# Turning the first layer's attention weights: 32x32 blocks on the vector engine and 16 small transfers in place of TensorE transposes

## The chip, the cores and the metric

One core of one Trainium2 chip. The metric is the time of the program on the device in microseconds (us), measured on whole executions; the profile is one further execution, recorded by the hardware profiler.

## What is computed

Two graph layers over 128 graphs of 128 nodes with 256 features (all float32). The first is a single-head graph attention with a residual, the second an eight-head attention weighted by the adjacency, with an output projection, a residual and a layer norm.

```python
# layer 0
feat_proj = feats @ fc_w.T + fc_b
logits = q + swapaxes(k)                    # q, k: one number per node
masked = logits + (1.0 - adj_mat) * NEG_INF
masked = where(masked >= 0, masked, 0.01 * masked)
atten = softmax(masked)                     # 128 x 128 per graph
x = einsum('bnm,bmh->bnh', atten, feat_proj) + feats
# layer 1, eight heads of 32
q, k, v = (x @ W.T + b split into heads)
logits = q k^T / sqrt(32) + log(clip(adj, 1e-8))
out = softmax(logits) @ v
out = layer_norm(x + out @ Wo.T + bo) * gamma + beta
```

## The kernel before

The 128 graphs go in 32 groups of four (`G = 4`, `T = 32`). Layer 1 handles a group in two pairs, p = 0 and p = 1. Each engine has its own hand-written order: a start (`enter`), 28 slots t = 6..33 (`iteration`), and an end (`leave`). In slot t several groups are at work at once: t-1 gets its first projection (`project_x`), t-2 its first-layer softmax, t-3 its aggregation and K projection, t-4 its Q and V projections and its scores, t-5 its second attention. So what moves from group t-2's place to group t-3's happens one slot later for the same group.

The first layer's attention weights `atten` come from GpSimd with the target node on the partitions (`normalise_atten`, L1367). The aggregation needs them the other way round. Before, TensorE transposes the four graphs into a PSUM bank (`transpose_atten`, L385, bank use "ET"), and ScalarE copies the bank to `attenT` (`copy_attenT`, L728). `aggregate(u, c)` (L395) then makes half c of the features: 32 matmuls of 32 columns of weights by 128, in groups of four side by side. VectorE adds bias and input to each half (`make_x1T`, L1060).

The order on TensorE in a slot, around the change: `attend(t-5, 0)` (L482 and L490), `aggregate(t-3, 1)` (L395), `scores(t-4, 0)` (L436), two `project_x` with `values` between them, `project_out(t-5, 0)` (L507 and L514), `project_x` 2, `transpose_shifts(t-4, 0)` (L442), `project_x` 3, `transpose_atten(t-2)` (L385), `shifted_scores(t-4, 0)` (L449 and L455), `attend(t-5, 1)`, `aggregate(t-2, 0)`, `scores(t-4, 1)`, `values`, and the K projection.

Three waits on TensorE matter. `shifted_scores` waits for `shiftsT`, which VectorE makes in `spread_shiftsT` (L1082) behind `mean_variance` (L1110, L1114). `scores` overwrites the four banks `s_ps` that `exp_scores` on ScalarE (L766, four instructions) reads, and so waits for all four. `aggregate` waits for `attenT`:

```python
at_least(pe, exp_ready, R * m)            # in scores
dve.wait_ge(y_filled, m + 1)              # in mean_variance, L1110
pe.wait_ge(drained["ET"], u.n + 1)        # in aggregate
```

The two banks `f_ps[0]` and `f_ps[1]` serve the projections, the aggregation and the transposes in turn; `BANK_USES` writes the turns out, and each `fill` waits until the use before it has been drained. All DMAs are issued by SyncE (SP), in its own order.

Of the kernel before, what the change touches and what calls it, by code (L numbers as in the profile page):

```python
# [7 lines left out]
B, N, D = 128, 128, 256  # L8
H = 8
DK = D // H  # L10
P = 128
C = D // P
R = P // DK
G = 4
# [15 lines left out]


BANK_USES = [
    [("kb", 2), ("Q1", 4), ("fp0", 1), ("fp1", 1), ("fp3", 1), ("AG0", 2), ("K1", 3)],
    [("Q0", 4), ("AG1", 3), ("V0", 4), ("fp2", 1), ("ET", 2), ("V1", 4), ("K0", 3)],
]
LEADING_USES = [
# [6 lines left out]
]  # L43
FIRST_GRAPH = {3: 3}
TRAILING_USES = [
    [("Q1", T - 2), ("K1", T - 1), ("Q1", T - 1)],
    [("Q0", T - 2), ("AG1", T - 1), ("V0", T - 2), ("V1", T - 2), ("K0", T - 1), ("Q0", T - 1), ("V0", T - 1), ("V1", T - 1)],
]
WHERE = {name: (b, place, lag) for b, uses in enumerate(BANK_USES) for place, (name, lag) in enumerate(uses)}


@dataclass(frozen=True)
# [18 lines left out]
def gat_then_attention(nc, xT, adj, adjT, fc_w, fc_wT, vectors, qk_b, wT, row_vectors, out):  # L71
    with ExitStack() as ctx:
        def sb(name, *shape):
            return ctx.enter_context(nc.sbuf_tensor(name, [P, *shape], F32))
# [11 lines left out]
        def sem(name):  # L86
            return ctx.enter_context(nc.semaphore(name))
# [21 lines left out]
        xT_in = [sb(f"xT_in{i}", C, G, N) for i in range(3)]  # L109
        xT_parts = [halves_of("xT0", C, G, N), halves_of("xT1", C, G, N)]  # L110
        adj_in, adjT_in = sb("adj_in", G, N), sb("adjT_in", G, N)
        mask, adj_clip = sb("mask", G, N), sb("adj_clip", G, N)
        fp = [sb("fp0", G, D + 2), sb("fp1", G, D + 2)]
        q_eff = sb("q_eff", G)
# [39 lines left out]
        weights_hi, weights_split = sem("weights_hi"), sem("weights_split")  # L154
        xT_loaded = [sem(f"xT_loaded{i}") for i in range(3)]
        adj_loaded, adjT_loaded = sem("adj_loaded"), sem("adjT_loaded")
        filled = {name: sem(f"filled_{name}") for name in WHERE}
        drained = {name: sem(f"drained_{name}") for name in WHERE}
        xT_hi_ready, xT_split = sem("xT_hi_ready"), sem("xT_split")
# [76 lines left out]
        def lives(k, first=0):  # L236

            return first <= k < T
# [15 lines left out]
        def _(sp):  # L254
# [9 lines left out]
            def load_adjT(u):  # L264
                at_least(sp, clip_ready, u.n)
                sp.dma_start(adjT_in[:, :, :], adjT[u.n]).then_inc(adjT_loaded, 16)

            def store(k, p):
                if is_last(k) and p == PAIRS - 1:
                    for s in range(S):  # L270
                        sp.wait_ge(last_out[s], 1)
                        sp.dma_start(out_g[k.n, p][:, s], out_sb[p][:, s, :]).then_inc(out_stored[p], 16)
                    return
                sp.wait_ge(out_ready, nth(k, p) + 1)
                sp.dma_start(out_g[k.n, p], out_sb[p][:, :, :]).then_inc(out_stored[p], 16)
# [23 lines left out]
            def iteration(t):  # L299
                if lives(t, 2):  # L300
                    load_adj(Group(t))
                if lives(t, 3):
                    load_xT(Group(t))
                if lives(t - 6):
                    store(Group(t - 6), 1)
                if lives(t - 3, 1):
                    load_adjT(Group(t - 3))
                if lives(t - 5):
                    store(Group(t - 5), 0)

# [20 lines left out]
        def _(pe):  # L331
# [49 lines left out]
            def transpose_atten(u):  # L381
                bank = fill("ET", u)
                pe.wait_ge(atten_ready, u.n + 1)
                for g in range(G):
                    last = tr(bank[:, g * N:(g + 1) * N], atten[:, g, :], ident[:, :])  # L385
                has_filled(last, "ET")

            def aggregate(u, c):

                bank = fill(f"AG{c}", u)  # L390
                pe.wait_ge(drained["ET"], u.n + 1)
                for g in range(G):
                    for r in range(R):
                        f0 = c * P + r * DK
                        last = mm(bank[r * DK:(r + 1) * DK, g * N:(g + 1) * N], fp[u.parity][:, g, f0:f0 + DK],  # L395
                                  attenT[:, g, :], start=True, stop=True)
                has_filled(last, f"AG{c}")
# [170 lines left out]
            def leave():  # L568
# [3 lines left out]
                project(Group(T - 2), "Q", wq, 1)  # L572
                shifted_scores(Group(T - 3), 1)
                attend(Group(T - 3), 0)
                aggregate(Group(T - 1), 1)
                scores(Group(T - 2), 0)
                values(Group(T - 2), 0)
# [30 lines left out]
            def iteration(t):  # L608
# [10 lines left out]
                if lives(t - 5):  # L619
                    shifted_scores(Group(t - 5), 1)  # L620
                    attend(Group(t - 5), 0)
                if lives(t - 3, 1):
                    aggregate(Group(t - 3), 1)
                if lives(t - 4):
# [12 lines left out]
                    transpose_shifts(Group(t - 4), 0)  # L637
                if lives(t - 1, 2):
                    project_x(Group(t - 1), 3)
                if lives(t - 2, 1):  # L640
                    transpose_atten(Group(t - 2))
                if lives(t - 4):
                    shifted_scores(Group(t - 4), 0)
                if lives(t - 5):
                    attend(Group(t - 5), 1)
                if lives(t - 2, 1):
                    aggregate(Group(t - 2), 0)
                if lives(t - 4):
                    scores(Group(t - 4), 1)
                    values(Group(t - 4), 1)  # L650
# [48 lines left out]
        def _(act):  # L699
# [26 lines left out]
            def copy_attenT(u):  # L726
                bank = bank_of("ET", u)
                has_drained(fn(attenT[:, :, :], bank[:, :], ACT.Copy), "ET")  # L728
# [178 lines left out]
            def iteration(t):  # L907
# [35 lines left out]
                    inverse_deviation(Group(t - 5), 0)  # L943
                if lives(t - 1, 2):
                    copy_fp(Group(t - 1), 3)
                if lives(t - 2, 1):
                    copy_attenT(Group(t - 2))
                if lives(t - 4):
                    exp_scores(Group(t - 4), 0, 0)
                    exp_scores(Group(t - 4), 0, 1)  # L950
# [54 lines left out]
        def _(dve):  # L1005
# [45 lines left out]
            def invert_sum0(u):  # L1051
                dve.wait_ge(exp0_ready, G * (u.n + 1))
                v.reciprocal(rinv0[:, :], sum0[:, :]).then_inc(rinv0_ready, 1)  # L1053

            def make_x1T(u, c):

                bank = bank_of(f"AG{c}", u)
                at_least(dve, x1T_split, C * (u.n - 1))
                at_least(dve, residT_ready, C * (u.n - 1))
                has_drained(v.scalar_tensor_tensor(x1T[u.parity][:, c, :, :], bank[:, :].rearrange("p (g n) -> p g n", g=G),  # L1060
                                                   fcb_col[:, c, :], xT_in[u.third][:, c, :, :],
                                                   ALU.add, ALU.add), f"AG{c}")
# [124 lines left out]
            def leave():  # L1187
                split_shifts(Group(T - 3), 1)
                mean_variance(Group(T - 4), 1)
                spread_shiftsT(Group(T - 3), 1)  # L1190
                scale_rows(Group(T - 4), 1)
                make_x1T(Group(T - 1), 1)
                normalise(Group(T - 3), 0)
                row_max(Group(T - 2), 0, 0)
# [53 lines left out]
            def iteration(t):  # L1248
# [12 lines left out]
                    leaky_relu(Group(t - 2))  # L1261
                if lives(t - 1, 2):
                    make_mask(Group(t - 1))
                if lives(t - 3, 1):
                    make_x1T(Group(t - 3), 1)
                if lives(t - 5):
# [19 lines left out]
                if lives(t - 4):  # L1286
                    clip_adj(Group(t - 4))
                if lives(t - 2, 1):
                    make_x1T(Group(t - 2), 0)
                if lives(t - 5):  # L1290
                    normalise(Group(t - 5), 1)
                if lives(t - 4):
# [63 lines left out]
        def _(pool):  # L1356
# [7 lines left out]

            def normalise_atten(u):
                pool.wait_ge(rinv0_ready, u.n + 1)
                g_.tensor_tensor(atten[:, :, :], exp0[:, :, :], rinv0[:, :].unsqueeze(2).to_broadcast([P, G, N]),  # L1367
                                 ALU.mult).then_inc(atten_ready, 1)

# [179 lines left out]
```

## Time and profile before

| what | value |
|---|---|
| median of three runs | 911.63 us (910.68 to 912.96) |
| the profiled execution | 913.25 us; its span, first to last instruction, 911.1 us |
| TensorE matmul busy | 886.0 us, 97% |
| VectorE busy | 691.6 us, 76% |
| GpSimd busy | 686.1 us, 75% |
| ScalarE busy | 609.8 us, 67% |
| DMA | 54.32 MB in 33,411 packets |
| mean granted TensorE clock | 0.998 |

Busy time is the share of the span in which an instruction runs. An engine with a high share may still wait at places, and an engine with a low share may hold another one up at one place in each slot; both are read from the timeline of a slot.

### The profile page before, as it was taken

How to read it: one execution, taken by the hardware profiler on the slowest of the kernel's cores; microseconds unless marked ns; L12 is line 12 of the kernel's file. 1: busy time of each engine (PE TensorE's matmuls, PEld its weight loads, DVE VectorE, ACT ScalarE, POOL GpSimd, SP SyncE). 2: the span in 40 equal slices, each digit the busy share in tenths (PEclk: the TensorE clock that was granted, in tenths of full speed). 3: DMA queues.
4: the chain of work that ended last, by engine and by line, in shares of the span. 5: the costliest groups of instructions: out<-in, count | busy, mean ns of one | idle time of the engine just before them, and what ended most of it. 6: DMA issues, size and time to landing. Idle time of an engine off the chain costs nothing.

```text
span 911.1 us, 33403 instructions
## 1 busy us (share of the span) xinstructions
PE 886.0 (97%) x14250; PEld 797.1 (87%) x14250; DVE 691.6 (76%) x1397; ACT 609.8 (67%) x1321; POOL 686.1 (75%) x546
## 2 busy tenths in 40 slices
PE   9899999999999999999999999999999999999975
PEld 7788999989999888999998999999899999897865
DVE  3568778878777867877887877787787778777676
ACT  4565777666677666677766667767667776666543
POOL 2367877787977778887778797777888777867764
PEclk9999999999999999999999999999999999999999
DMA  5102222211221121122122122212112221111011
GB/s 196 48 25 71 72 60 60 60 56 53 71 72 60 49 71 48 60 73 60 60 60 60 48 72 72 60 48 71 49 60 72 60 71 49 37 37 36 26 37 36
DMA packets 33411, 54.32 MB, mean 60 GB/s; under 512 B 2928, under 2 KB 20848, under 8 KB 33264
## 3 DMA queue, kind: packets, MB, share of 16 engines
q1 hardware_dynamic: 33264, 52.19, 18.6%
q8 instruction: 114, 1.87, 0.9%
q14 instruction: 33, 0.27, 0.1%
HBM read 35.40 MB, written 16.78 MB: 57 GB/s over the span
## 4 chain that ended last, share of the span: by engine, by line
PE 92%; DVE 4%; ACT 2%; issue 1%; POOL 1%; DVEq 0%; ACTq 0%
PE f_ps L338 39%; PE a_ps L514 9%; PE s_ps L436 7%; PE a_ps L482 7%; PE f_ps L395 6%; PE s_ps L455 6%; PE o_ps L490 6%; PE s_ps L449 3%; PE a_ps L507 3%; PE f_ps L385 1%; PE f_ps L378 1%; DVE neg_max L1067 1%; PE s_ps L357 1%; PE s_ps L442 1%; ACT probs L766 1%
## 5 line engine op out<-in xcount | busy, mean ns | idle before, releaser
L1381 POOL TENSOR_TENSOR probs<-probs,adj_clip 128x512 f32<-128x512 f32 x252 | 335.5, 1348 | 98.7 <-ACT probs L766 98.3
L1067 DVE TENSOR_REDUCE neg_max<-s_ps 128x4 f32<-128x512 f32 x256 | 163.5, 679 | 3.2 <-PE s_ps L436 3.2
L1060 DVE SCALAR_TENSOR_TENSOR x1T<-f_ps,cols,xT_in 128x512 f32<-128x512 f32 x64 | 48.1, 751 | 148.3 <-PE f_ps L395 148.0
L766 ACT ACTIVATE probs<-s_ps 128x512 f32<-128x512 f32 x256 | 132.6, 603 | 29.9 <-PE s_ps L455 26.9
L1393 POOL TENSOR_TENSOR out_gamma<-scaled,rows 128x512 f32<-128x512 f32 x63 | 84.5, 1341 | 25.4 <-DVE scaled L1134 25.4
L1095 DVE TENSOR_TENSOR OT_lo<-OT,OT_hi 128x512 fp32r<-128x512 f32 x64 | 87.4, 1366 | 2.0 <-ACT OT_hi L745 2.0
L1373 POOL TENSOR_TENSOR x1T_lo<-x1T,x1T_hi 128x512 fp32r<-128x512 f32 x62 | 77.8, 1272 | 12.6 <-ACT x1T_hi L734 12.6
L1367 POOL TENSOR_TENSOR atten<-exp,rinv 128x512 f32<-128x512 f32 x32 | 33.3, 1041 | 70.0 <-DVE rinv L1053 70.0
L1402 POOL TENSOR_TENSOR out_sb<-out_gamma,rows 128x512 f32<-128x512 f32 x63 | 82.1, 1303 | 0.2
L1362 POOL TENSOR_TENSOR xT_lo<-xT_in,xT_hi 128x512 fp32r<-128x512 f32 x62 | 79.0, 1294 | 4.1 <-ACT xT_hi L712 4.1
L780 ACT ACTIVATE log_var<-mean_var,eps_col 128x2 f32<-128x2 f32 x64 | 18.9, 296 | 94.4 <-DVE mean_var L1114 93.5
L338 PE MATMUL f_ps<-fcw_hi,xT_hi 128*128 128x258 f32 x256 | 78.6, 307 | 1.0 <-ACT fp L716 1.0
L514 PE MATMUL a_ps<-wo_hi,OT_hi 128*128 128x256 f32 x252 | 76.1, 302 | 3.2 <-DVE OT_lo L1095 3.2
L338 PE MATMUL f_ps<-wv_hi,x1T_hi 128*128 128x256 f32 x256 | 76.0, 297 | 1.3 <-DVE x1T_lo L1303 1.3
L436 PE MATMUL s_ps<-KT,QT 32*128 32x128 f32 x2048 | 75.1, 283 | 1.4 <-ACT probs L766 1.2
L755 ACT ACTIVATE KT<-f_ps,cols 128x512 f32<-128x512 f32 x64 | 44.1, 689 | 47.5 <-PE f_ps L338 47.5
L436 PEld LDWEIGHTS s_ps<-KT,QT 32*128 32x128 f32 x2048 | 63.0, 186 | 14.0 <-issue 13.6
L338 PE MATMUL f_ps<-fcw_hi,xT_lo 128*128 128x258 f32 x256 | 72.5, 283 | 0.0
L338 PE MATMUL f_ps<-fcw_lo,xT_hi 128*128 128x258 f32 x256 | 72.5, 283 | 0.0
L338 PE MATMUL f_ps<-wv_lo,x1T_hi 128*128 128x256 f32 x256 | 72.4, 283 | 0.0
L338 PE MATMUL f_ps<-wv_hi,x1T_lo 128*128 128x256 f32 x256 | 72.3, 282 | 0.0
L514 PE MATMUL a_ps<-wo_hi,OT_lo 128*128 128x256 f32 x252 | 70.7, 281 | 0.0
(133 smaller groups left out, 2628.4 us busy)
## 6 DMA issues: line engine op xcount, KB each, us to landing
xT_in<-in_xT SPq DMA_DIRECT2D x32, 512.0 KB, 3.6
out<-out_sb SPq DMA_DIRECT2D x63, 256.0 KB, 2.2
adj_in<-in_adj SPq DMA_DIRECT2D x32, 256.0 KB, 2.8
adjT_in<-in_adjT SPq DMA_DIRECT2D x32, 256.0 KB, 3.2
w_in<-in_wT SPq DMA_DIRECT2D x1, 1024.0 KB, 8.1
fcw_nat<-in_fc_w SPq DMA_DIRECT2D x1, 256.0 KB, 3.0
fcw_in<-in_fc_wT SPq DMA_DIRECT2D x1, 256.0 KB, 4.6
rows<-in_row_vectors SPq DMA_DIRECT2D x1, 256.0 KB, 9.7
```

Of the source, the lines that this page charges most:

```text
L338: last = mm(psum, a, b, start=(n == 0), stop=(n == len(steps) - 1))
L436: last = mm(s_ps[r][:, j * N:(j + 1) * N], QT[k.parity][q, o, S * p + s, :], KT[k.parity][q, o, S * p + s, :], start=True, stop=True)
L482: last = mm(a_ps[r * DK:(r + 1) * DK, n], ones[:, :], probs[p][:, r, s, o, :], start=True, stop=True)
L514: last = mm(y_ps[:, s * D:(s + 1) * D], x, w, start=False, stop=(s == S - 1 and n == len(steps) - 1))
L766: fn(probs[p][:, r, :, :, :], s_ps[r][:, :], ACT.Exp).then_inc(exp_ready, 1)
L1067: v.tensor_reduce(neg_max[:, r, :], s_ps[r][:, :].rearrange("p (j n) -> p j n", j=S * C), AX_X, ALU.max, negate=True).then_inc(max_ready, 1)
L1095: v.tensor_tensor(OT_parts[1][:, :, :, :], OT[:, :, :, :], OT_parts[0][:, :, :, :].bitcast(F32), ALU.subtract).then_inc(OT_split, 1)
L1362: g_.tensor_tensor(xT_parts[u.parity][1][:, c, :, :], xT_in[u.third][:, c, :, :], xT_parts[u.parity][0][:, c, :, :].bitcast(F32), ALU.subt ...
L1373: g_.tensor_tensor(x1T_parts[k.parity][1][:, c, :, :], x1T[k.parity][:, c, :, :], x1T_parts[k.parity][0][:, c, :, :].bitcast(F32), ALU.sub ...
L1381: g_.tensor_tensor(probs[p][:, r, :, :, :], probs[p][:, r, :, :, :], adj_clip[:, S * p:S * (p + 1), :].unsqueeze(2).to_broadcast([P, S, C, ...
L1393: g_.tensor_tensor(out_gamma[:, :, :], scaled[:, :, :], gamma_row[:, :].unsqueeze(1).to_broadcast([P, S, D]), ALU.mult).then_inc(gamma_rea ...
L1402: g_.tensor_tensor(out_sb[p][:, :, :], out_gamma[:, :, :], beta_row[:, :].unsqueeze(1).to_broadcast([P, S, D]), ALU.add).then_inc(out_read ...
```

## The change

For the groups from 4 on, VectorE turns `atten` in 32x32 blocks, each block in its own place (`turn_atten`, where `make_x1T(t-2, 0)` stood), and SP copies the 16 blocks of each graph to their transposed places with 16 transfers, one for each pair of block row and block column, each covering the four graphs (`move_blocks`). A transfer is 32 partitions by four graphs by 32 numbers, 16 KB in runs of 128 bytes. TensorE's four transposes of a group, ScalarE's copy and the bank use "ET" go. Because the turned weights arrive later, `aggregate(.., 0)` moves from slot position "t-2, behind `attend(t-5, 1)`" to "t-3, behind `attend(t-5, 0)`", just ahead of `aggregate(t-3, 1)`, and the first `make_x1T` moves in the same way. `BANK_USES` follows. Groups 0 to 3 keep the old way, in `enter`.

```diff
--- before.py
+++ after.py
@@ -30,8 +30,8 @@
 
 
 BANK_USES = [
-    [("kb", 2), ("Q1", 4), ("fp0", 1), ("fp1", 1), ("fp3", 1), ("AG0", 2), ("K1", 3)],
-    [("Q0", 4), ("AG1", 3), ("V0", 4), ("fp2", 1), ("ET", 2), ("V1", 4), ("K0", 3)],
+    [("kb", 2), ("Q1", 4), ("AG0", 3), ("fp0", 1), ("fp1", 1), ("fp3", 1), ("K1", 3)],
+    [("Q0", 4), ("AG1", 3), ("V0", 4), ("fp2", 1), ("V1", 4), ("K0", 3)],
 ]
 LEADING_USES = [
     [("fp0", 0), ("fp1", 0), ("fp3", 0), ("fp0", 1), ("fp1", 1), ("fp3", 1), ("AG0", 0), ("K1", 0), ("Q1", 0),
@@ -43,10 +43,12 @@
 ]
 FIRST_GRAPH = {3: 3}
 TRAILING_USES = [
-    [("Q1", T - 2), ("K1", T - 1), ("Q1", T - 1)],
+    [("Q1", T - 2), ("AG0", T - 1), ("K1", T - 1), ("Q1", T - 1)],
     [("Q0", T - 2), ("AG1", T - 1), ("V0", T - 2), ("V1", T - 2), ("K0", T - 1), ("Q0", T - 1), ("V0", T - 1), ("V1", T - 1)],
 ]
 WHERE = {name: (b, place, lag) for b, uses in enumerate(BANK_USES) for place, (name, lag) in enumerate(uses)}
+WHERE["ET"] = (1, None, None)
+SPREAD_FROM = 4
 
 
 @dataclass(frozen=True)
@@ -109,6 +111,7 @@
         xT_in = [sb(f"xT_in{i}", C, G, N) for i in range(3)]
         xT_parts = [halves_of("xT0", C, G, N), halves_of("xT1", C, G, N)]
         adj_in, adjT_in = sb("adj_in", G, N), sb("adjT_in", G, N)
+        turned = sb("turned", G, N)
         mask, adj_clip = sb("mask", G, N), sb("adj_clip", G, N)
         fp = [sb("fp0", G, D + 2), sb("fp1", G, D + 2)]
         q_eff = sb("q_eff", G)
@@ -154,6 +157,7 @@
         weights_hi, weights_split = sem("weights_hi"), sem("weights_split")
         xT_loaded = [sem(f"xT_loaded{i}") for i in range(3)]
         adj_loaded, adjT_loaded = sem("adj_loaded"), sem("adjT_loaded")
+        turned_ready, attenT_moved = sem("turned_ready"), sem("attenT_moved")
         filled = {name: sem(f"filled_{name}") for name in WHERE}
         drained = {name: sem(f"drained_{name}") for name in WHERE}
         xT_hi_ready, xT_split = sem("xT_hi_ready"), sem("xT_split")
@@ -265,6 +269,15 @@
                 at_least(sp, clip_ready, u.n)
                 sp.dma_start(adjT_in[:, :, :], adjT[u.n]).then_inc(adjT_loaded, 16)
 
+            def move_blocks(u):
+
+                sp.wait_ge(turned_ready, u.n - SPREAD_FROM + 1)
+                sp.wait_ge(filled["AG1"], u.n)
+                for i in range(R):
+                    for j in range(R):
+                        a, b = slice(i * DK, (i + 1) * DK), slice(j * DK, (j + 1) * DK)
+                        sp.dma_start(attenT[b, :, a], turned[a, :, b]).then_inc(attenT_moved, 16)
+
             def store(k, p):
                 if is_last(k) and p == PAIRS - 1:
                     for s in range(S):
@@ -305,6 +318,8 @@
                     store(Group(t - 6), 1)
                 if lives(t - 3, 1):
                     load_adjT(Group(t - 3))
+                if lives(t - 2, 1):
+                    move_blocks(Group(t - 2))
                 if lives(t - 5):
                     store(Group(t - 5), 0)
 
@@ -388,7 +403,10 @@
             def aggregate(u, c):
 
                 bank = fill(f"AG{c}", u)
-                pe.wait_ge(drained["ET"], u.n + 1)
+                if u.n < SPREAD_FROM:
+                    pe.wait_ge(drained["ET"], u.n + 1)
+                else:
+                    pe.wait_ge(attenT_moved, 16 * R * R * (u.n - SPREAD_FROM + 1))
                 for g in range(G):
                     for r in range(R):
                         f0 = c * P + r * DK
@@ -572,6 +590,7 @@
                 project(Group(T - 2), "Q", wq, 1)
                 shifted_scores(Group(T - 3), 1)
                 attend(Group(T - 3), 0)
+                aggregate(Group(T - 1), 0)
                 aggregate(Group(T - 1), 1)
                 scores(Group(T - 2), 0)
                 values(Group(T - 2), 0)
@@ -619,6 +638,8 @@
                 if lives(t - 5):
                     shifted_scores(Group(t - 5), 1)
                     attend(Group(t - 5), 0)
+                if lives(t - 3, 4):
+                    aggregate(Group(t - 3), 0)
                 if lives(t - 3, 1):
                     aggregate(Group(t - 3), 1)
                 if lives(t - 4):
@@ -637,14 +658,10 @@
                     transpose_shifts(Group(t - 4), 0)
                 if lives(t - 1, 2):
                     project_x(Group(t - 1), 3)
-                if lives(t - 2, 1):
-                    transpose_atten(Group(t - 2))
                 if lives(t - 4):
                     shifted_scores(Group(t - 4), 0)
                 if lives(t - 5):
                     attend(Group(t - 5), 1)
-                if lives(t - 2, 1):
-                    aggregate(Group(t - 2), 0)
                 if lives(t - 4):
                     scores(Group(t - 4), 1)
                     values(Group(t - 4), 1)
@@ -943,8 +960,6 @@
                     inverse_deviation(Group(t - 5), 0)
                 if lives(t - 1, 2):
                     copy_fp(Group(t - 1), 3)
-                if lives(t - 2, 1):
-                    copy_attenT(Group(t - 2))
                 if lives(t - 4):
                     exp_scores(Group(t - 4), 0, 0)
                     exp_scores(Group(t - 4), 0, 1)
@@ -1051,6 +1066,12 @@
             def invert_sum0(u):
                 dve.wait_ge(exp0_ready, G * (u.n + 1))
                 v.reciprocal(rinv0[:, :], sum0[:, :]).then_inc(rinv0_ready, 1)
+
+            def turn_atten(u):
+
+                dve.wait_ge(atten_ready, u.n + 1)
+                at_least(dve, attenT_moved, 16 * R * R * (u.n - SPREAD_FROM))
+                v.transpose(turned[:, :, :], atten[:, :, :]).then_inc(turned_ready, 1)
 
             def make_x1T(u, c):
 
@@ -1189,6 +1210,7 @@
                 mean_variance(Group(T - 4), 1)
                 spread_shiftsT(Group(T - 3), 1)
                 scale_rows(Group(T - 4), 1)
+                make_x1T(Group(T - 1), 0)
                 make_x1T(Group(T - 1), 1)
                 normalise(Group(T - 3), 0)
                 row_max(Group(T - 2), 0, 0)
@@ -1261,6 +1283,8 @@
                     leaky_relu(Group(t - 2))
                 if lives(t - 1, 2):
                     make_mask(Group(t - 1))
+                if lives(t - 3, 4):
+                    make_x1T(Group(t - 3), 0)
                 if lives(t - 3, 1):
                     make_x1T(Group(t - 3), 1)
                 if lives(t - 5):
@@ -1286,7 +1310,7 @@
                 if lives(t - 4):
                     clip_adj(Group(t - 4))
                 if lives(t - 2, 1):
-                    make_x1T(Group(t - 2), 0)
+                    turn_atten(Group(t - 2))
                 if lives(t - 5):
                     normalise(Group(t - 5), 1)
                 if lives(t - 4):
@@ -1364,6 +1388,7 @@
 
             def normalise_atten(u):
                 pool.wait_ge(rinv0_ready, u.n + 1)
+                at_least(pool, turned_ready, u.n - SPREAD_FROM)
                 g_.tensor_tensor(atten[:, :, :], exp0[:, :, :], rinv0[:, :].unsqueeze(2).to_broadcast([P, G, N]),
                                  ALU.mult).then_inc(atten_ready, 1)
```

## Rows read from the trace of the kernel before

**Rows 1.** The page: busy time of TensorE, and shares of the chain that ended last.
```profile
PE 886.0 (97%) x14250; PEld 797.1 (87%) x14250; DVE 691.6 (76%) x1397; ACT 609.8 (67%) x1321; POOL 686.1 (75%) x546
...
PE 92%; DVE 4%; ACT 2%; issue 1%; POOL 1%; DVEq 0%; ACTq 0%
```

**Rows 2.** Timeline of TensorE, one slot: start us, us, instruction, count.
```profile
423.22 0.28 PE L514 MATMUL a_ps<-wo_hi,OT_lo 128*128 128x256 f32 x1
...
424.78 0.29 PE L338 MATMUL f_ps<-fcw_hi,xT_lo 128*128 128x258 f32 x1
424.90 0.60 PE L385 MATMUL f_ps<-ident,atten 128*128 128x128 f32 x4
425.43 0.51 PE L449 MATMUL s_ps<-shiftsT,ones_r 32*128 32x512 f32 x4
...
427.66 1.06 PE L490 MATMUL o_ps<-probs,V 128*32 128x128 f32 x32
428.53 1.06 PE L395 MATMUL f_ps<-attenT,fp 128*32 128x128 f32 x32
429.52 1.17 PE L436 MATMUL s_ps<-KT,QT 32*128 32x128 f32 x32
...
439.86 0.40 PE L338 MATMUL f_ps<-x1T_hi,wq_lo 128*128 128x512 f32 x1
440.18 0.51 PE L449 MATMUL s_ps<-shiftsT,ones_r 32*128 32x512 f32 x4
...
443.28 1.06 PE L395 MATMUL f_ps<-attenT,fp 128*32 128x128 f32 x32
...
452.31 0.51 PE L449 MATMUL s_ps<-shiftsT,ones_r 32*128 32x512 f32 x4
```

**Rows 3.** Timeline of VectorE in the same slot; brackets: idle before, and releaser.
```profile
423.53 0.76 DVE L1110 BATCH_NORM_STATS2 stats<-a_ps 128x6 f32<-128x256 f32 x2
...
424.57 0.66 DVE L1082 TENSOR_TENSOR shiftsT<-s_ps,select_col 128x512 fp32r<-128x512 f32 x1
...
426.16 0.42 DVE L1024 TENSOR_SCALAR adj_clip<-adjT_in 128x512 f32<-128x512 f32 x1
429.66 0.75 DVE L1060 SCALAR_TENSOR_TENSOR x1T<-f_ps,cols,xT_in 128x512 f32<-128x512 f32 x1 [3.08 <-PE f_ps L395]
430.32 0.68 DVE L1090 TENSOR_TENSOR OT<-o_ps,rinv 128x512 f32<-128x512 f32 x1
...
435.58 1.32 DVE L1030 TENSOR_SCALAR q_eff<-fp,logit_bias 128x4 f32<-128x4 f32 x1
...
439.06 0.66 DVE L1082 TENSOR_TENSOR shiftsT<-s_ps,select_col 128x512 fp32r<-128x512 f32 x1
```

**Rows 4.** Timeline of all engines where one slot ran late.
```profile
317.24 0.66 DVE L1082 TENSOR_TENSOR shiftsT<-s_ps,select_col 128x512 fp32r<-128x512 f32 x1
...
317.95 0.50 PE L449 MATMUL s_ps<-shiftsT,ones_r 32*128 32x512 f32 x4
```

**Rows 5.** Timeline of ScalarE in the slot of rows 2.
```profile
426.91 2.07 ACT L766 ACTIVATE probs<-s_ps 128x512 f32<-128x512 f32 x4 [0.77 <-PE s_ps L455]
...
429.49 0.63 ACT L774 ACTIVATE rinv<-log_sums 128x512 f32<-128x512 f32 x1
```

**Rows 6.** Timeline of TensorE in the last groups, with no aggregation in between.
```profile
867.23 0.51 PE L449 MATMUL s_ps<-shiftsT,ones_r 32*128 32x512 f32 x4 [0.29 <-DVE shiftsT L1082]
...
870.91 1.17 PE L436 MATMUL s_ps<-KT,QT 32*128 32x128 f32 x32 [0.40 <-ACT probs L766]
```

**Rows 7.** The page: DMA queue by packets, MB, share of 16 engines.
```profile
q1 hardware_dynamic: 33264, 52.19, 18.6%
```

**Rows 8.** Timeline of SP's queue: ten issues back to back at the start, the last two.
```profile
4.79 0.58 SPq L319 DMA_DIRECT2D rows<-in_row_vectors  x1
5.41 0.61 SPq L266 DMA_DIRECT2D adjT_in<-in_adjT  x1
```

**Rows 9.** Landing times of the 63 stores issued at L275.
```profile
DMA to landing us min/median/max: 2.1/2.2/5.1
```

## The prediction

> **What bounds the kernel now.** I read the page first, then the waits, then the timeline of one slot engine by engine. TensorE is busy 97% of the span and holds 92% of the chain that ended last; VectorE stands at 76%, GpSimd at 75%, ScalarE at 67% [rows 1]. So a microsecond taken from TensorE looks like a microsecond won. The timeline of a slot says under what condition. From one `shifted_scores` of pair 0 (425.43) to the next (452.31) a slot takes 26.88 us [rows 2], and TensorE has no gap in it. But two of its waits are nearly due. (a) `shiftsT` for pair 0 is finished at 424.57 + 0.66 = 425.23, and L449, which needs it, starts at 425.43: 0.20 us later [rows 2, 3]. Once in the trace `shiftsT` came late, at 317.90, and L449 started at 317.95 [rows 4]: the shortest step from one to the other is 0.05, so the real cover is 0.15 us. (b) The four exponentials of ScalarE run from 426.91 to 428.98 [rows 5], and `scores` may overwrite their banks only then; it starts at 429.52 [rows 2]. What fills the time on TensorE is the attending, and the aggregation behind it.
>
> The change takes away work right in front of both waits. The question is how much of it comes out on the other side.
>
> **Part 1: the four transposes.** They start at 424.90, L449 starts at 425.43. The step ahead of L449 isn't all theirs: ahead of the pair 1 one, where a projection stands in front, the step from the last matmul is 440.18 - 439.86 = 0.32, of which a 512-column matmul takes 0.23 (its neighbours' spacing), so 0.09 belongs to the change of shape. Projections of 258 columns follow each other at 0.12 (424.78 to 424.90). Without the transposes TensorE would be at L449 at 424.78 + 0.12 + 0.09 = 424.99, 0.44 us earlier [rows 2]. That is 28 x 0.44 = 12.3 us for the 28 groups from 4 on, if nothing else stood in the way.
>
> It does. `shiftsT` comes out of a chain that starts on TensorE: the last matmul of `project_out` starts at 423.22 and ends at 423.50, L1110 starts at 423.53 and L1082 ends at 425.23 [rows 2, 3]. None of this gets shorter; the chain only moves with `project_out`. So L449 can't start before 425.28, and of 0.44 us 0.15 are won: 28 x 0.15 = 4.2 us. The remaining 0.29 becomes a wait of TensorE for VectorE in every slot.
>
> **Part 2: the half aggregation that moves.** One aggregation costs TensorE 0.87 us in a row with its like (427.66 to 428.53, the same for the other pair) [rows 2]. Its new place is ahead of `scores(t-4, 0)`; all of it counts there, since it stands ahead of `project_out`, and with it ahead of the chain to `shiftsT`: +0.87. VectorE now adds both halves one behind the other; that takes its queue back by the same 0.87, as the second half is filled 0.87 after the first, so it isn't later against `project_out` than before, when L1110 started as soon as `project_out` was done.
>
> In its old place it stood between `attend(t-5, 1)` and `scores(t-4, 1)`. Without it TensorE is at `scores` 0.87 earlier, but the exponentials aren't. The end of the trace shows this very order, attend then scores, in two places. L449 to L436 takes 870.91 - 867.23 = 3.68 there, with 0.40 us of waiting for ScalarE's `probs` [rows 6], against 429.52 - 425.43 = 4.09 with the aggregation [rows 2]. So 0.41 us is won, not 0.87: 0.46 becomes a wait for ScalarE. That ScalarE no longer copies `attenT` doesn't help, because it idles 0.77 us ahead of the exponentials and starts when `shifted_scores` has filled its banks [rows 5].
>
> Bounds of part 2, for each slot: from +0.87 - 0.87 = 0 (both covers hold) to +0.87 - 0.41 = +0.46. I take the upper end, as it is read from the same order of the same instructions.
>
> **Part 3: VectorE's turning.** No row shows this instruction. The nearest are one pass over 128x512 from SBUF at 0.42 (L1024) and the 128x512 two-operand pass at 0.68 (L1090); for the upper bound I take 1.32, what even a 128x4 operation took when held up (L1030). Its place is behind `adj_clip`, 426.58, where VectorE idled 3.08 us for the aggregation [rows 3]. The next instruction, `normalise(t-5, 1)`, needs `rinv`, ready at 429.49 + 0.63 = 430.12 [rows 5]; cover 3.5 us. It costs nothing at 0.42 and nothing at 1.32; without that cover 0.68 a slot would be up to 19 us. `normalise` itself used to start at 430.32 and moves to about 430.18, so VectorE gains 0.14 there, off the path.
>
> The Trainium skill (SBUF — State Buffer, Who interferes with whom) has a vector instruction with one SBUF input stay out of GpSimd's way, and one with two contend with it. By that the turning takes its own pass only; no row here shows a transpose. The sum is the same either way.
>
> **Part 4: the 16 transfers.** SP issues them between `load_adjT(t-3)` and `store(t-5, 0)`. They can start when the turning is done, about 427.3, and the last has to land before TensorE is at the first aggregation of the next slot: 443.28, plus the 0.31 of longer slot, 443.6. Ten issues back to back at the start go at up to 5.41 - 4.79 = 0.62 each [rows 8]: 16 x 0.62 = 9.9 us, to 437.2. Stores land in 2.2 us, at most 5.1 [rows 9]: 439.4, at worst 442.3. By packets: 16 transfers x 32 partitions x 4 runs = 2048, 128 on each of 16 engines. The queue's packets took 0.186 x 911.1 x 16 / 33264 = 0.0815 us each [rows 7], for a mean of 1.6 KB; 128 x 0.0815 = 10.4 us, which lands at about 440. Margin 3 to 4 us: no cost. The upper bound has no row; the price begins where an issue takes over (443.6 - 427.3 - 2.2) / 16 = 0.88 us, or a packet 0.11 us. Behind it in SP's queue stands only the store, which gives its buffer back a slot later. `load_adj` and `load_xT` come at 442 and 445, after all of it.
>
> The Trainium skill (DMA: Bandwidth & Descriptors, Specifications) wants at least 512 bytes for full rate, and here each run has 128. The same page (Anatomy of one DMA) gives 2.0 us fixed for a DMA; were the sixteen to pay it one after the other, an estimate of 32 us would pass the 16 us there are, and TensorE would wait some 16 us in each slot. This case's loads overlap instead: they were issued 0.62 apart and less.
>
> **Sum.** Per slot -0.15 + 0.87 - 0.41 = +0.31 us, 28 times: +8.7 us. On TensorE this is 0.44 us less work and 0.75 us more waiting. The profiled execution took 913.25, so 922.0; it lay 1.6 above the median of the runs, 911.63, and against that the time is 920.3. In `leave` VectorE is the later engine already, and the moved aggregation there is one of the 28.
>
> **Rivals.** (1) The covers hold: TensorE saves its 12.3 us and the time is 899.3. This needs `shiftsT` and the exponentials 0.3 and 0.5 us earlier, and nothing in the change makes them so. 0.04. (2) One of the waits is not binding, for instance since ScalarE starts its exponentials earlier. Without the wait for ScalarE a slot changes by 0.87 - 0.87 - 0.15 = -0.15, faster, 907.4: 0.07. This decides the sign where the wait for the exponentials falls under 0.46 - 0.31 = 0.15. Without the wait for `shiftsT`, 0.87 - 0.41 - 0.44 = +0.02, no change, 912.2: 0.09. (3) A third wait, at L449 of pair 1. There `shiftsT` ends at 439.72 and L449 starts at 440.18 [rows 2, 3]: cover 0.41, exactly what TensorE now gains ahead of it. It holds if VectorE's queue moves up as well. It has a 1.32 us hold-up at L1030 in it, whose end hangs on where GpSimd stands, and GpSimd moves by 0.15 or so; 0.18 a slot would give +5, 925.3. 0.13. (4) The transfers are late, because a small packet or an issue costs more than the bounds above. At 1.0 us an issue the last lands at 445.5, 1.9 us late: up to 28 x 1.9 = 53 us, 973. Nothing in the trace speaks for it, but nothing shows such a transfer. 0.11. My forecast, with its own range of 917 to 924: 0.56.
>
> **How the numbers follow.** A measurement of this kernel can tell about 0.3%, 2.7 us, from no change. Faster is (1) and the first of (2): 0.11. The same is the second of (2) and little else: 0.10. Slower is the rest: 0.79. For the range I leave out (1) and (4), 0.15, and take in the others with some room: 907 to 928.
>
> **What the profile after would show.** Four transposes at L385 a group only for groups 0 to 3. The slot at 27.19 instead of 26.88. TensorE idle ahead of L449 of pair 0, some 0.3 us, released by `shiftsT`, in 28 slots; TensorE idle ahead of L436 of pair 1, some 0.4 to 0.46 us, released by `probs`; L449 to L436 of pair 1 at 3.68. TensorE busy down by about 12 us and its idle up by about 21. No wait ahead of L395 for a DMA. VectorE idle ahead of `normalise(.., 1)`, released by `rinv`. Wrong would be shown by a wait of L395 for the transfers, by L449 of pair 0 starting with no idle ahead of it, or by a wait at L449 of pair 1.

## The result and the profile after

The changed kernel takes 922.45 us (median of four runs, 922.16 to 922.70), against 912.30 for the kernel before in the same comparison (910.68 to 913.33). The ratio over the executions compared is 1.0116, 95% interval 1.0104 to 1.0128: slower by 1.2%, where 920.3 us had been forecast. (The two medians alone give 1.0111.) TensorE does less work, and the kernel is slower. Single executions far above the others of their kernel (2209.6 us once for the kernel before, 1719.4 and 960.0 once each in two of the runs below) are left out of all ratios.

The page of the profile after: the span, busy time, then the share of the chain by engine.

```profile
span 920.4 us, 33681 instructions
...
PE 878.1 (95%) x14138; PEld 787.0 (86%) x14138; DVE 664.5 (72%) x1425; ACT 593.1 (64%) x1293; POOL 685.7 (74%) x546
...
PE 81%; DVE 9%; ACT 8%; issue 2%; POOL 1%; DVEq 0%; ACTq 0%
```

TensorE's share of the chain falls from 92% [rows 1] to 81%; VectorE's rises from 4% to 9% and ScalarE's from 2% to 8%. Who put them there is in the waits of TensorE: engine and line, what it waited for, us in total, times, longest. First before, then after:

```profile
PE s_ps L449 <- DVE shiftsT L1082: 3.9, 4, 1.5
...
PE s_ps L436 <- ACT probs L766: 1.2, 3, 0.4
```

```profile
PE s_ps L454 <- ACT probs L783: 11.7, 29, 0.4
PE s_ps L467 <- DVE shiftsT L1103: 10.8, 31, 1.5
```

The timeline of TensorE in the same slot as [rows 2] (`shifted_scores` is L467 now, `scores` L454, the aggregation L413):

```profile
426.43 0.28 PE L353 MATMUL f_ps<-fcw_hi,xT_lo 128*128 128x258 f32 x1
426.93 0.51 PE L467 MATMUL s_ps<-shiftsT,ones_r 32*128 32x512 f32 x4 [0.22 <-DVE shiftsT L1103]
...
429.15 1.06 PE L508 MATMUL o_ps<-probs,V 128*32 128x128 f32 x32
430.61 1.17 PE L454 MATMUL s_ps<-KT,QT 32*128 32x128 f32 x32 [0.40 <-ACT probs L783]
...
444.37 1.93 PE L413 MATMUL f_ps<-attenT,fp 128*32 128x128 f32 x64
446.23 1.17 PE L454 MATMUL s_ps<-KT,QT 32*128 32x128 f32 x32
...
454.11 0.51 PE L467 MATMUL s_ps<-shiftsT,ones_r 32*128 32x512 f32 x4 [0.22 <-DVE shiftsT L1103]
```

The slot takes 454.11 - 426.93 = 27.18 us, where it took 26.88. Both waits stand where the cover had been: ahead of L467, and between the attending (L508) and L454. L467 to L454 takes 430.61 - 426.93 = 3.68 us, the figure of [rows 6]. The brackets count only time in which no matmul is in flight, so the delays are larger than they show: L467 comes 0.50 behind the last projection instead of the 0.21 worked out for it, 0.29 late. The two aggregations run back to back and take 446.23 - 444.37 = 1.86 us, where one took 0.99 in that place before (443.28 to 444.27): the moved one costs 0.87 there. The other slots are like this one: of the 26 steps between `shifted_scores` of pair 0 in full slots 24 take 27.16 to 27.20 us.

VectorE in the same slot, against [rows 3]:

```profile
425.18 0.76 DVE L1131 BATCH_NORM_STATS2 stats<-a_ps 128x6 f32<-128x256 f32 x2 [0.42 <-PE a_ps L532]
...
426.21 0.66 DVE L1103 TENSOR_TENSOR shiftsT<-s_ps,select_col 128x512 fp32r<-128x512 f32 x1
...
427.81 0.42 DVE L1039 TENSOR_SCALAR adj_clip<-adjT_in 128x512 f32<-128x512 f32 x1
428.14 0.70 DVE L1074 STREAM_TRANSPOSE turned<-atten 128x512 f32<-128x512 f32 x1
431.65 0.69 DVE L1111 TENSOR_TENSOR OT<-o_ps,rinv 128x512 f32<-128x512 f32 x1 [2.81 <-ACT rinv L791]
```

L1131 waits 0.42 us for `project_out`, so VectorE isn't behind. The chain from `project_out` to `shiftsT` still takes its time (426.87 - 425.18 = 1.69, before 1.70), and L467 starts 0.06 behind its end. The block transpose takes 0.70 us and VectorE idles 2.81 us behind it: hidden.

SyncE (SP) with the 16 transfers of this slot; a row of 16 is merged:

```profile
428.25 0.33 SPq L270 DMA_DIRECT2D adjT_in<-in_adjT  x1
428.87 11.05 SPq L279 DMA_DIRECT2D attenT<-turned  x16
439.97 0.59 SPq L288 DMA_DIRECT2D out<-out_sb  x1
```

An issue takes 0.69 us of SP's queue, and each transfer lands in 1.9 us (median of 448; 1.8 to 3.5). The last issue ends at 439.92, so its data is in place at about 441.8 at the latest; L413 needs it at 444.37: 2.5 us to spare.

### The profile page after: what moved, and what is told of

Same layout as the page of the kernel before. It is cut to its first block, busy times and chain, and to the rows that moved or that the text cites. A ratio compares the mean times of both kernels' runs of the same rounds, so it can differ in the third digit from the quotient of the medians.

```text
span 920.4 us, 33681 instructions
## 1 busy us (share of the span) xinstructions
PE 878.1 (95%) x14138; PEld 787.0 (86%) x14138; DVE 664.5 (72%) x1425; ACT 593.1 (64%) x1293; POOL 685.7 (74%) x546
## 4 chain that ended last, share of the span: by engine, by line
PE 81%; DVE 9%; ACT 8%; issue 2%; POOL 1%; DVEq 0%; ACTq 0%
PE f_ps L353 35%; PE a_ps L532 9%; PE s_ps L454 7%; ACT probs L783 7%; PE s_ps L473 6%; PE f_ps L413 6%; PE a_ps L500 4%; PE o_ps L508 3%; PE s_ps L467 3%; PE a_ps L525 3%; DVE stats L1131 3%; DVE shiftsT L1103 2%; PE f_ps L393 1%; DVE neg_max L1088 1%; PE s_ps L372 1%
## 5 line engine op out<-in xcount | busy, mean ns | idle before, releaser
L1111 DVE TENSOR_TENSOR OT<-o_ps,rinv 128x512 f32<-128x512 f32 x64 | 43.9, 686 | 86.1 <-ACT rinv L791 86.1
L454 PE MATMUL s_ps<-KT,QT 32*128 32x128 f32 x2048 | 75.1, 282 | 12.1 <-ACT probs L783 11.7
L454 PEld LDWEIGHTS s_ps<-KT,QT 32*128 32x128 f32 x2048 | 63.8, 186 | 25.8 <-issue 25.4
L353 PE MATMUL f_ps<-fcw_hi,xT_hi 128*128 128x258 f32 x256 | 78.6, 307 | 1.0 <-ACT fp L733 0.9
L353 PE MATMUL f_ps<-wv_hi,x1T_hi 128*128 128x256 f32 x256 | 75.8, 296 | 1.3 <-DVE x1T_lo L1327 1.3
L762 ACT ACTIVATE OT_hi<-OT 128x512 fp32r<-128x512 f32 x64 | 40.4, 632 | 53.0 <-DVE OT L1111 50.9
L353 PE MATMUL f_ps<-fcw_lo,xT_hi 128*128 128x258 f32 x256 | 72.5, 283 | 0.0
L353 PE MATMUL f_ps<-fcw_hi,xT_lo 128*128 128x258 f32 x256 | 72.4, 283 | 0.0
L353 PE MATMUL f_ps<-wv_lo,x1T_hi 128*128 128x256 f32 x256 | 72.3, 282 | 0.0
L353 PE MATMUL f_ps<-wv_hi,x1T_lo 128*128 128x256 f32 x256 | 72.2, 282 | 0.0
L473 PEld LDWEIGHTS s_ps<-QT,KT 32*128 32x128 f32 x2048 | 68.8, 189 | 2.6
```

The lines of the kernel that those rows point to most:

```text
L353: last = mm(psum, a, b, start=(n == 0), stop=(n == len(steps) - 1))
L454: last = mm(s_ps[r][:, j * N:(j + 1) * N], QT[k.parity][q, o, S * p + s, :], KT[k.parity][q, o, S * p + s, :], start=True, stop=True)
L473: last = mm(s_ps[r][:, j * N:(j + 1) * N], KT[k.parity][q, o, S * p + s, :], QT[k.parity][q, o, S * p + s, :], start=False, stop=(j == S * ...
```

## The experiments

All are timed against the kernel before on the same chip (medians 911.7 to 912.5). "Slot" is the step between two `shifted_scores` of pair 0, in the middle of the profile. The diffs show the main lines of each edit.

**The move alone**, in the kernel before:

```diff
-                if lives(t - 2, 1):
-                    aggregate(Group(t - 2), 0)
...
+                if lives(t - 3, 4):
+                    aggregate(Group(t - 3), 0)
```

> The kernel before with the move alone: aggregate(t-3, 0) and its make_x1T one slot later, behind attend(t-5, 0); TensorE's transposes and ScalarE's copy stay. Two covers theory: a slot changes by +0.87 - 0.41 = +0.46 us, to 27.34; TensorE waits about 0.4 us for probs ahead of the scores of pair 1 and not for shiftsT ahead of the shifted scores of pair 0. 28 slots: +12.9 us against before, about 925, slower than with the whole change. Rival (the moved aggregation is neutral on TensorE and the loss comes from the transfers or from the vector engine's transpose): slot 26.88, time as before, 912.

Measured: 925.19, ratio 1.0145 (1.0131 to 1.0160). Two `shifted_scores` of pair 0, TensorE:

```profile
456.20 0.51 PE L449 MATMUL s_ps<-shiftsT,ones_r 32*128 32x512 f32 x4
...
483.53 0.51 PE L449 MATMUL s_ps<-shiftsT,ones_r 32*128 32x512 f32 x4
```

27.33 apart. Its waits in the slots are for `probs` alone (30 waits for `probs`, 4 for `shiftsT`, as many of the latter as before). With no DMA and no block transpose in it, the loss is there, and larger than with the whole change.

**The transposes taken out alone**, the aggregation in its old place with old weights:

```diff
-                if lives(t - 2, 1):
-                    transpose_atten(Group(t - 2))
...
-                if lives(t - 2, 1):
-                    copy_attenT(Group(t - 2))
```

> The kernel before with the transposes, the copy of attenT and the ET bank use left out from group 4 on; the aggregation stays where it was and reads the weights of group 3 again (that part of the computation is left out). Two covers theory: of 0.44 us of TensorE work in a slot only 0.15 comes out, slot 26.73, -4.2 us, about 908; TensorE waits for shiftsT ahead of the shifted scores of pair 0 in every slot, starting 0.05 us after it. Rival (the cover holds, VectorE follows): slot 26.44, -12.3 us, about 900.

Measured: 908.84, ratio 0.9965 (0.9951 to 0.9979). Two `shifted_scores` of pair 0 again:

```profile
448.24 0.51 PE L450 MATMUL s_ps<-shiftsT,ones_r 32*128 32x512 f32 x4 [0.22 <-DVE shiftsT L1079]
...
474.94 0.51 PE L450 MATMUL s_ps<-shiftsT,ones_r 32*128 32x512 f32 x4 [0.22 <-DVE shiftsT L1079]
```

26.70 apart, each behind a wait for `shiftsT`. Of 12.3 us of TensorE's work some 3 to 4 come out. The two parts add up to the whole: +0.46 and -0.16 a slot make +0.30, and the slot grew by 0.30.

**The changed kernel without its transfers:**

```diff
-                if lives(t - 2, 1):
-                    move_blocks(Group(t - 2))
...
-                    pe.wait_ge(attenT_moved, 16 * R * R * (u.n - SPREAD_FROM + 1))
+                    pe.wait_ge(turned_ready, u.n - SPREAD_FROM + 1)
```

> The changed kernel without the 16 transfers of a group; VectorE still turns the blocks, the aggregation reads the weights of group 3 again (the placing of the blocks is left out). Two covers theory: the transfers are hidden, slot 27.18 and about 922 as with the change. Rival (448 transfers cost time through SP's queue, or by holding up loads or VectorE): nearer to 912.

Measured: 921.05, ratio 1.0100 (1.0082 to 1.0119), slot 455.13 - 427.94 = 27.19. The slot is the same with and without the 448 transfers: they are hidden. A cost of 1 us over the whole kernel can't be excluded from the medians.

**Giving the covers back, first attempt.** A cover is TensorE's own work that fills the time until another engine is done. Four runs: `values` ahead of `scores`; `project_x` 1 behind `project_out`; both; and both in the kernel before.

```diff
+                    values(Group(t - 4), 1)
                     scores(Group(t - 4), 1)
-                    values(Group(t - 4), 1)
```

> The changed kernel with values(t-4, 1) ahead of scores(t-4, 1) in the slots: 1.4 us of TensorE work between the attending and the scores. Two covers theory: the wait for the exponentials (0.46 us a slot) is gone, the one for shiftsT stays: slot 26.72, -12.9 us against the change, about 909.6. Rival (scores 1.4 us later hold up VectorE's row maxima and so the shifts of pair 1): a new wait at the shifted scores of pair 1, and less than half of that gain.

Measured: 928.42, ratio 1.0180 (1.0158 to 1.0202), slot mostly 27.36. The expectation missed. The rival is right that scores this late hold VectorE up, but the new wait stands elsewhere, ahead of the Q projection. VectorE and TensorE in one slot (its `shifted_scores` starts at 376.29):

```profile
382.37 1.89 DVE L1088 TENSOR_REDUCE neg_max<-s_ps 128x4 f32<-128x512 f32 x3 [0.65 <-PE s_ps L454]
...
386.61 1.32 DVE L1045 TENSOR_SCALAR q_eff<-fp,logit_bias 128x4 f32<-128x4 f32 x1
388.03 1.13 DVE L1049 SCALAR_TENSOR_TENSOR logit<-f_ps,q_eff,mask 128x128 f32<-128x128 f32 x4
```

```profile
388.78 0.27 PE L460 MATMUL s_ps<-ident,shifts 128*128 128x128 f32 x1
389.21 0.50 PE L353 MATMUL f_ps<-x1T_hi,wq_hi 128*128 128x512 f32 x1 [0.16 <-DVE logit L1049]
```

VectorE now waits for the scores and comes late to `q_eff`, which takes 1.32 us for 128x4 numbers and ends with GpSimd's third instruction (387.93; that one ends at 387.90). It is late with the logits, whose bank the Q projection needs. L353 follows L460 by 0.43 us, where it is 0.02 in the changed kernel: 0.41 lost. Another 0.21 goes ahead of L393, which comes 8.81 us behind `shifted_scores` and not 9.06, though 0.46 of waiting is gone. Together that is more than the 0.46 won.

```diff
+                if lives(t - 5):
+                    project_out(Group(t - 5), 0)
                 if lives(t - 1, 2):
                     project_x(Group(t - 1), 1)
-                if lives(t - 5):
-                    project_out(Group(t - 5), 0)
...
+                if lives(t - 3, 1):
+                    upper_x1T(Group(t - 3))
                 if lives(t - 1, 2):
                     copy_fp(Group(t - 1), 1)
-                if lives(t - 3, 1):
-                    upper_x1T(Group(t - 3))
```

> The changed kernel with project_x(t-1, 1) behind project_out(t-5, 0) instead of ahead of it, and ScalarE's x1T_hi ahead of the copy of that projection. y_filled comes 0.72 us earlier against the shifted scores. Two covers theory: the wait for shiftsT (0.29 us a slot) is gone, since VectorE idled 0.42 us ahead of L1131; the one for the exponentials stays: slot 26.89, -8.1 us, about 914.3. Rival (the copy of the projection and ScalarE's order hold something else up): gain under 4 us, with a new wait.

Measured: 916.10, ratio 1.0052 (1.0033 to 1.0071), slot 451.17 - 424.14 = 27.03: half of the 0.29, so the expectation missed by the other half. What is late next, VectorE of this kernel:

```profile
449.93 0.25 DVE L1135 BATCH_NORM_AGGREGATE mean_var<-stats 128x2 f32<-128x6 f32 x2
450.42 0.69 DVE L1103 TENSOR_TENSOR shiftsT<-s_ps,select_col 128x512 fp32r<-128x512 f32 x1 [0.24 <-PE s_ps L460]
```

`shiftsT` has two sources. With `mean_variance` early it waits for `transpose_shifts` on TensorE (L460), which stood too close ahead of its user.

> The changed kernel with both reorderings. Two covers theory: both waits gone, slot 26.43, TensorE without gap again, -0.75 us a slot, 21 us under the change and about 12 us under before: 901. Rival (a third wait, at the shifted scores of pair 1 or at the transfers, becomes due as the slot gets shorter): between 903 and 912.

Measured: 921.82, ratio 1.0120 (1.0093 to 1.0148). Missed: the new wait for the logits, from `values` ahead of `scores`, is in it 26 times. The slot is mostly 27.22, 0.14 under the run with `values` first.

> The kernel before with the same two reorderings, as a control. Two covers theory: before had no wait there, so nothing is won: 26.87 a slot, 912 within 2 us. Rival (the reorderings are good in themselves): as much under before as both covers gain on the changed kernel, 890 to 900.

Measured: 921.34, ratio 1.0103 (1.0086 to 1.0121), slot 27.13. Both theories missed: before had no wait to lose, but the new order has a price there too. Of the 0.26 us a slot 0.20 arises between the aggregation and L378, which comes 9.68 us behind `shifted_scores` and not 9.48, with no wait in between. There `values` ahead of `scores` makes two more changes between the 128*128 matmuls and those of 32 rows or columns; the 0.21 of the run with `values` first is the same price.

**Second attempt, with what these showed:** `transpose_shifts` ahead of `project_x` 2 as well; then, in a second run, only the first half of `values` (0.72 us) ahead of `scores`. ScalarE's order is that of the run with `project_x` 1 moved.

```diff
+                if lives(t - 5):
+                    project_out(Group(t - 5), 0)
                 if lives(t - 1, 2):
                     project_x(Group(t - 1), 1)
-                if lives(t - 5):
-                    project_out(Group(t - 5), 0)
+                if lives(t - 4):
+                    transpose_shifts(Group(t - 4), 0)
                 if lives(t - 1, 2):
                     project_x(Group(t - 1), 2)
...
+                    values(Group(t - 4), 1, [0])
                     scores(Group(t - 4), 1)
-                    values(Group(t - 4), 1)
+                    values(Group(t - 4), 1, [1])
```

> The changed kernel with project_x(t-1, 1) behind project_out(t-5, 0) and transpose_shifts(t-4, 0) ahead of project_x(t-1, 2). The run with the first of these alone gave a slot of 27.02, not 26.89, because shiftsT then waited for transpose_shifts and not for mean_variance. With both chains given cover: slot 26.89, about 914 less what the start varies, 8 us under the change; no wait for shiftsT. Rival (a third chain, ScalarE's rstd or the scaling, sets shifted scores or attend): slot stays at 27.02, 916.

Measured: 912.14, ratio 1.0002 (0.9991 to 1.0012): as fast as before, as expected. The only execution profiled is the one of 960.0 us: 19 of its 26 full slots take 26.84 to 26.97, and no wait for `shiftsT` is left in them; the other seven, of 33 to 34 us, are taken up in the last section.

> As the one before, and values(t-4, 1) cut in two: its first graph (0.72 us) stands between the attending and the scores of pair 1, its second behind them. Scores then come 0.26 us later than when they waited for the exponentials, not 0.95 later as with all of values ahead. Two covers theory: both waits gone, slot 26.43, 21 us under the change and 12 under before: about 900. Rival (the queue of VectorE behind the row maxima is already due, as with values first): a wait for logit or shiftsT of pair 1, slot 26.6 to 26.9, 905 to 913.

Measured: 905.54, ratio 0.9937 (0.9917 to 0.9957): faster than the kernel before by 0.6%, than the changed one by 17 us. The expected time was about 900; this one lies in the rival's range, but the wait that the rival names isn't there. The page:

```profile
PE 877.4 (97%) x14138; PEld 785.6 (87%) x14138; DVE 684.4 (76%) x1425; ACT 593.8 (66%) x1293; POOL 686.7 (76%) x546
```

Its timeline of TensorE, with the split `values` around L455:

```profile
423.48 0.28 PE L353 MATMUL f_ps<-wv_hi,x1T_lo 128*128 128x256 f32 x1
423.69 1.17 PE L455 MATMUL s_ps<-KT,QT 32*128 32x128 f32 x32
...
446.17 0.51 PE L468 MATMUL s_ps<-shiftsT,ones_r 32*128 32x512 f32 x4
```

The slot takes 446.17 - 419.58 = 26.59; no wait stands in it. The 0.16 over the expected 26.43 is the price of the two more changes of shape on TensorE, 0.18 to 0.21 in the runs with `values` moved: 423.48 to 423.69 is 0.21 where matmuls of this kind follow each other at 0.12.

> The kernel before with the same reorderings, as a control. Before had no gap on TensorE, so nothing can be won: slot 26.87 if VectorE's queue stands scores 0.72 later, up to 27.1 if it does not; 912 to 918. Rival (the reordering is what wins, not the transposes' removal): as much under before as the reordered changed kernel, about 900.

Measured: 925.48, ratio 1.0145 (1.0128 to 1.0162), slot 483.80 - 456.46 = 27.34. The rival is out: the reordering isn't good in itself. It costs the kernel before 13 us and wins the changed one 17. The expectation, 912 to 918, missed as well. Of the 0.47 us a slot 0.18 is the changes of shape (L378 at 9.66 and not 9.48). Most of the rest is in TensorE's weight loads, which wait for `shifts` in every slot, where in the kernel before they did so 5 times in all:

```profile
PEld s_ps L443 <- DVE shifts L1078: 10.1, 32, 1.0
```

**The clock at the end.** Two stretches of the changed kernel's profile, by window: us, busy time (instructions) of TensorE's matmuls, its weight loads, VectorE, ScalarE and GpSimd, then the granted clock, the DMA share and GB/s.

```profile
836.00:838.00 2.00, 2.00 (x40) 1.65 (x40) 0.62 (x2) 1.56 (x4) 2.00 (x2) 0.50 0.70 229
...
888.00:890.00 2.00, 2.00 (x40) 1.74 (x40) 0.44 (x2) 0.28 (x1) 1.38 (x1) 0.50 0.00 0
```

TensorE runs at 1.2 GHz there and not at 2.4, for about 3.4 us each, and has idled 0.79 and 1.27 us shortly before the first, 0.76 and 1.27 before the second. The same stages in the profile before ran at 1.00, the second one behind the same idle times (0.76 and 1.27). So the idle time alone doesn't decide it.

```diff
+                if t == T + 1:
+                    pe.wait_ge(drained["AG0"], t - 2)
+                    keep_busy(6, f_ps[0])
                 if lives(t - 4):
                     transpose_shifts(Group(t - 4), 0)
+                if t == T + 1:
+                    keep_busy(10, f_ps[0])
```

The same stands in `leave` for the last group; the second run has 3 and 5 in place of 6 and 10.

> The changed kernel with 6 dummy matmuls ahead of transpose_shifts and 10 ahead of shifted_scores, pair 0, in the last slot and for the last group in leave, where TensorE idled 0.79 and 1.27 us. Clock theory: the profile of the changed kernel shows the clock granted at 0.50 in two stretches of some 4 us behind these idle times; with the idle time filled the clock stays at 1.00 and each stretch gets about 1.1 us shorter: -2.3 us against the change, about 920. Rival (the falls of the clock are not tied to this idle time, or the rest over the predicted +8.7 comes from elsewhere in the end phase): 922 or more, with stretches at 0.50 as before.

Measured: 922.38, ratio 1.0118 (1.0102 to 1.0134). Both stretches are at 1.00, but in each place the 16 dummy matmuls took 3.7 us and the next `shifted_scores` came some 1.2 us late, which gave the gain back.

> The changed kernel with 3 and 5 dummy matmuls in place of 6 and 10: a dummy took 0.22 us and not the 0.12 assumed, so that 16 of them overran the idle time by 1.2 us in each of two places and gave back what the clock had cost. Now 0.66 and 1.1 us in gaps of 0.79 and 1.27. Clock theory: granted clock 1.00 throughout the end, 2 us under the change in those executions in which the clock fell, about 920.3. Rival (executions differ in where the clock falls, and the median of the change carries little of it): 922.

Measured: 921.35, ratio 1.0111 (1.0097 to 1.0125). Both stretches are at 1.00, and from the last slot's `shifted_scores` of pair 0 to the last group's of pair 1 the profile is 2.3 us shorter than the changed kernel's (62.70 against 64.97). The median is 1.1 us lower, by the ratios 0.5, and the intervals overlap. The mean granted clock differs from one execution to the next in every kernel (0.995 to 0.999 in 17 of the kernel before), so a fall in one profile needn't stand in the median.

## Why the prediction was right, and where it was off

**The transposes.** Forecast: 0.44 us of work a slot, 0.15 won. The run without them gave 0.16 (26.86 to 26.70), and L450 behind a wait for `shiftsT` in each slot. This is shown.

**The moved aggregation.** Forecast: +0.87 in its new place, -0.41 in its old one. Alone it gave +0.46. The 0.87 had been read from the attending, a row of the same shape (427.66 to 428.53); the second aggregation in a row took just that. That the saving is 0.41 had been read from the one place in the trace where the same order stood already, and it is what the slots show: 3.68 from L467 to L454.

**The slot.** 27.18 against a forecast of 27.19. Two waits took over 0.75 us of TensorE's time in a slot, behind 0.44 us less work.

**The turning and the transfers.** Both were hidden, as forecast. The transpose took 0.70 us, within its bounds. The transfers' issue was under-priced: 0.69 us each where 0.62, read from other transfers at the start, had been taken. That left 2.5 us of margin and not 3 to 4. As to the Trainium skill (DMA: Bandwidth & Descriptors, Anatomy of one DMA), its 2.0 us of fixed time, fitted there for DMAs issued from GpSimd, agrees with the 1.9 us to landing of these, which went from SP. The serial case that the prediction worked out beside it did not come: the sixteen stood 0.69 apart. Runs of 128 bytes, under the 512 that the Trainium skill wants (the same page, Specifications), cost no time in the slots.

**The third wait.** `shiftsT` of pair 1 was put at a tie with its user. It has 0.60 us (440.67 to 441.27): L1045 took 0.69 us in this slot and in most others, and not 1.32. That is in part luck, as the prediction could not say where GpSimd would stand. With `values` ahead of `scores` the same line took 1.32 again, and TensorE waited for the logits.

**Busy and idle.** The page's busy time falls by 7.9 us where about 12 were forecast, and span less busy grows by 17 where 21 were. The run without the transposes alone lost 12.1 us of busy time (886.0 to 873.9), so the work is as forecast. What is missing was not taken apart: the low clock lengthens what it runs, and the end of the last matmul ahead of a wait counts as busy.

**The size.** 8.7 us were forecast, 10.6 measured by the ratio (9.5 to 11.7), 10.2 by the two medians. The slots gave what was forecast: the 26 full ones take 707.26 us together against 698.81, 8.45 more. Among them are two of 27.46 and 27.51, in which `shiftsT` came late; the kernel before has one such, of 27.05. The profile has two falls of the clock in the end phase that the sum had no term for, 2.3 us. In the medians filling the gaps gave 1.1 us or less, so how much of the 1.9 this is stays open.

## What to carry to other kernels

Before taking work off the busiest engine, ask which of its waits that work covers, and how late the other side of each wait is: on an engine at 97% here 0.44 us of work was worth 0.16, and moving 0.87 us from one place to another cost 0.46. Look for a place in the same trace where the new order already stands, as the last groups did here; it gives the price without an estimate. When a cover is lost, put other work there in the amount of the wait: half of `values` won 0.27 us a slot (26.86 to 26.59), where all of it lost.

## What the runs showed of the hardware

GpSimd can hold VectorE out for many instructions. In the run with both first reorderings VectorE's subtraction of two SBUF inputs (0.68 us when undisturbed) took 6.29 us, and on GpSimd five instructions ran without a gap meanwhile:

```profile
789.13 6.29 DVE L1116 TENSOR_TENSOR OT_lo<-OT,OT_hi 128x512 fp32r<-128x512 f32 x1
```

```profile
788.68 3.75 POOL L1406 TENSOR_TENSOR probs<-probs,adj_clip 128x512 f32<-128x512 f32 x3
792.39 2.47 POOL L1386 TENSOR_TENSOR xT_lo<-xT_in,xT_hi 128x512 fp32r<-128x512 f32 x2
```

It waited not for one of them but for all, and that slot took 33.76 us. In the other full slots the same line took 0.68 to 1.38. The profiled execution with `transpose_shifts` moved has this seven times: the line took 7.28 to 7.30 us, each time in a slot of 33.0 to 34.2 us, where the others take 26.86. One of them:

```profile
163.47 7.28 DVE L1116 TENSOR_TENSOR OT_lo<-OT,OT_hi 128x512 fp32r<-128x512 f32 x1
```

The Trainium skill (SBUF — State Buffer, Who interferes with whom) says that a vector instruction with two SBUF inputs contends with GpSimd's reads, and the trace agrees; here the wait went on over four boundaries between instructions. What decides this wasn't tried.
